# Four f32 projections turned into three f16 products each, with the value projection moved in front of queries and keys

**Trace summary.** One profiled execution on the slowest core, in us unless ns is written; L12 is line 12 of the kernel. 1 busy time (PEld: TensorE's weight loads), 2 busy tenths in 40 slices (PEclk: granted clock), 3 DMA queues, 4 the chain that ended last, 5 costly groups with the idle time before them and its releaser, 6 DMA issues. The chain is left out here.

```text
span 1955.0 us, 56065 instructions
## 1 busy us (share of the span) xinstructions
PE 1829.4 (94%) x24009; PEld 1306.5 (67%) x24009; DVE 1218.0 (62%) x1912; ACT 1327.1 (68%) x1676; POOL 1196.5 (61%) x603
## 2 busy tenths in 40 slices
PE   6879999999999999999999999999999988867898
PEld 3447777777777777777777777777767764345676
DVE  6986667666766676667666666666651123667752
ACT  5647776777677767776777777777778860677653
POOL 4537776777677767676777777777788980023112
PEclk9989999999999999999999999999999999988999
DMA  7300000000000000000000000000002200053324
GB/s 231 108 5 2 6 6 2 2 6 6 2 2 6 6 2 6 6 2 2 6 6 2 2 6 2 2 2 2 2 2 88 63 3 22 22 194 112 80 34 55
DMA packets 35457, 54.63 MB, mean 28 GB/s; under 512 B 3072, under 2 KB 19072, under 8 KB 35216
## 3 DMA queue, kind: packets, MB, share of 16 engines
q1 hardware_dynamic: 32528, 46.08, 7.3%
q0 software_dynamic: 2688, 4.98, 2.0%
HBM read 43.97 MB, written 6.03 MB: 26 GB/s over the span
## 5 line engine op out<-in xcount | busy, mean ns | idle before, releaser
L322 POOL TENSOR_TENSOR pl<-p,ph 128x1024 f16<-128x1024 f32 x512 | 1083.5, 2137 | 407.3 <-ACT ph L566 407.0
L638 DVE TENSOR_REDUCE cmx<-slot 128x2 f32<-128x1024 f32 x512 | 623.6, 1223 | 255.0 <-PE slot L370 254.6
L559 ACT ACTIVATE p<-slot 128x1024 f32<-128x1024 f32 x512 | 496.3, 1021 | 251.0 <-PE slot L386 250.9
L566 ACT ACTIVATE ph<-p 128x1024 f16<-128x1024 f32 x512 | 510.8, 1049 | 0.0
L411 PE MATMUL pv<-vt,ph 128*128 128x129 f16 x3072 | 387.8, 222 | 6.3 <-POOL pl L322 3.6
L413 PE MATMUL pv<-vt,pl 128*128 128x65 f16 x3072 | 371.0, 193 | 0.0
L411 PEld LDWEIGHTS pv<-vt,ph 128*128 128x128 f16 x3072 | 277.3, 97 | 112.0 <-issue 88.7
L359 PE MATMUL slot<-w_hl,store 128*128 128x128 f16 x4608 | 299.1, 219 | 0.3 <-ACT p L559 0.3
L359 PEld LDWEIGHTS slot<-w_hl,store 128*128 128x128 f16 x4608 | 276.3, 98 | 5.7 <-ACT p L559 0.7
L413 PEld LDWEIGHTS pv<-vt,pl 128*128 128x128 f16 x3072 | 279.1, 98 | 0.0
L347 PE MATMUL slot<-store,w_hl 128*128 128x256 f16 x1980 | 251.9, 273 | 0.3
(11 more groups left out here) (237 smaller groups left out, 2103.7 us busy)
## 6 DMA issues: line engine op xcount, KB each, us to landing
store<-in_ctxT SPq DMA_DIRECT2D x32, 384.0 KB, 3.6
store<-in_L_ffn_w_in SPq DMA_DIRECT2D x8, 1024.0 KB, 10.5
store<-in_L_ffn_w_out SPq DMA_DIRECT2D x8, 1024.0 KB, 12.7
store<-in_L_xattn_Wo SPq DMA_DIRECT2D x1, 2048.0 KB, 10.2
store<-in_L_xattn_Wq SPq DMA_DIRECT2D x2, 896.0 KB, 9.0
w_raw<-in_wk_pairs SPq DMA_DIRECT2D x8, 192.0 KB, 2.4
w_raw<-in_wv_pairs SPq DMA_DIRECT2D x8, 192.0 KB, 2.4
p<-in_x SPq DMA_DIRECT2D x4, 256.0 KB, 3.1
```

Source lines behind the costliest of these rows:

```text
L322: nc.gpsimd.tensor_tensor(PL[:, k % P_RING], p32[:, k % P32_RING], ph[:, k % P_RING], ALU.subtract).then_inc(pl_ready, 1)
L559: nc.scalar.activation(p32[:, k % P32_RING], W[:].rearrange("p h n -> p (h n)"), ACT.Exp, scale=EXP_SCALE).then_inc(exp_done, 1)
L566: nc.scalar.activation(ph[:, k % P_RING], p32[:, k % P32_RING], ACT.Copy).then_inc(ph_ready, 1)
L638: nc.vector.tensor_reduce(cmx[:, p % 2, :, 2 * (b % 2) + unit % 2, b // 2], W[:], X_AXIS, ALU.max).then_inc(m_red, 1)
```

**Timings so far.**

- time, median of 3 (lowest, highest): 1955.21 us (1955.11, 1958.23)
- profiled execution: time, span: 1957.09 us, 1955.0 us
- granted TensorE clock, mean: 0.984
- busy over the span: PE, DVE, ACT, POOL: 94%, 62%, 68%, 61%
- 1580 to 1600 us, last cycles of cross attention (4.57 us each): PE, DVE, ACT, POOL busy: 19.88, 3.41, 17.04, 18.62 of 20 us
- 1620 to 1640 us, projection with `Wo`: PE, DVE: 20.00, 2.06 of 20 us
- 1670 to 1680 us, query and key tiles: PE, DVE, ACT: 10.00, 8.78, 8.85 of 10 us
- first matmul behind cross attention: 1609.80 us

**Computes.**

```python
out = out.transpose(0, 2, 1, 3).reshape(B, Nq, INNER_DIM)      # cross attention, INNER_DIM = 1024
return out @ Wo + bo
...
q = (x @ Wq.T).reshape(B, S, H, Dh).transpose(0, 2, 1, 3)      # self attention, 512 x 512 weights
k = (x @ Wk.T).reshape(B, S, H, Dh).transpose(0, 2, 1, 3)
v = (x @ Wv.T).reshape(B, S, H, Dh).transpose(0, 2, 1, 3)
q = _rope_embed(q)
k = _rope_embed(k)
...
x = x + _L0_xattn_ref(_layernorm(x, axis=-1), ctx_768, ...)
x = x + _L0_attn_ref(_layernorm(x, axis=-1), ...)
x = x + _L0_ffn_ref(_layernorm(x, axis=-1), ...)
```

**Change tried.**

`Wo` of cross attention and `Wq`, `Wk`, `Wv` of self attention are split in f16 halves (256 times the weight, high and low). VectorE does it, in cycles 244 to 253 of cross attention, two of 20 pieces of 128x512 in each cycle, two operations a piece, at the end of its work in the cycle. ScalarE writes the high half of each turned tile (x16) and VectorE the low half, where VectorE made one f32 copy. Each product is then three f16 ones: high with high, high with low, low with high. The value projection comes ahead of the query and key tiles. `Wo` and the other weights are loaded later, since the halves need space of their own.

```diff
                 free(at)
                 sp.dma_start(k.x, a["x"][0].rearrange("(t p) d -> p t d", p=P)).then_inc(into["x"], 16)
-                at += PAIRS * D
+                at += 2 * PAIRS * D
...
+                def projection_weight(i):
+
+                    name, raw, halves, k = keep.projection_weights[i]
+                    if k == 0:
+                        dve.wait_ge(keep.loaded[name], 16)
+                        if i > 0:
+                            dve.wait_ge(keep.proj_w_split, i)
+                    nc.vector.tensor_scalar(halves[:, k, 0, :], raw[:, k, :], W_SCALE, None,
+                                            ALU.mult).then_inc(keep.proj_w_high, 1)
+                    dve.wait_ge(keep.proj_w_high, i + 1)
+                    nc.vector.scalar_tensor_tensor(out=halves[:, k, 1, :], in0=raw[:, k, :], scalar=W_SCALE,
+                                                   in1=halves[:, k, 0, :], op0=ALU.mult,
+                                                   op1=ALU.subtract).then_inc(keep.proj_w_split, 1)
...
                     row_and_weights(c, SB)
+                    at = 2 * (c - (BLOCKS - 2)) + len(keep.projection_weights)
+                    if 0 <= at < len(keep.projection_weights):
+                        projection_weight(at)
+                        projection_weight(at + 1)
...
-                pe.wait_ge(loaded["wo_x"], 16)
+                pe.wait_ge(keep.proj_w_split, PAIRS)
                 pe.wait_ge(o_turned_out, PAIRS)
                 for t in range(QT):
                     for k in range(PAIRS):
-                        i = nc.tensor.matmul(bank[4 + t][:], oT[:, k, t * P:(t + 1) * P], wo_x[:, k, :],
-                                             start=(k == 0), stop=(k == PAIRS - 1))
+                        for z, w in PRODUCTS:
+                            i = nc.tensor.matmul(bank[4 + t][:], oT[:, k, z, t * P:(t + 1) * P], wo_x[:, k, w, :],
+                                                 start=(k == 0 and z + w == 0), stop=(k == PAIRS - 1 and z == 1))
                     i.then_inc(y_ready, 1)
...
+                pe.wait_ge(keep.proj_w_split, w_ready["Wv"])
+                for t in range(QT):
+                    for k in range(DT):
+                        for z, w in PRODUCTS:
+                            i = nc.tensor.matmul(bank[4 + t][:], xT[:, k, z, t * P:(t + 1) * P], w_at["Wv"][:, k, w, :],
+                                                 start=(k == 0 and z + w == 0), stop=(k == DT - 1 and z == 1))
+                    i.then_inc(v_ready, 1)
                 for n, (name, m, _) in enumerate(TILES):
+                    if n < QT:
+                        pe.wait_ge(v_out, n + 1)
...
                     for k in range(DT):
-                        i = nc.tensor.matmul(bank[4 + n % 4][:], w_at[name][:, k, m * P:(m + 1) * P], xT[:, k, :],
-                                             start=(k == 0), stop=(k == DT - 1))
+                        for w, z in PRODUCTS:
+                            i = nc.tensor.matmul(bank[4 + n % 4][:], w_at[name][:, k, w, m * P:(m + 1) * P],
+                                                 xT[:, k, z, :], start=(k == 0 and z + w == 0),
+                                                 stop=(k == DT - 1 and w == 1))
                     i.then_inc(proj, 1)
...
-                pe.wait_ge(loaded["Wv"], 16)
                 pe.wait_ge(rope_done, 2 * DT)
-                for t in range(QT):
-                    for k in range(DT):
-                        i = nc.tensor.matmul(bank[4 + t][:], xT[:, k, t * P:(t + 1) * P], w_at["Wv"][:, k, :],
-                                             start=(k == 0), stop=(k == DT - 1))
-                    i.then_inc(v_ready, 1)
-                pe.wait_ge(v_out, QT)
...
+                for n in range(PAIRS):
+                    act.wait_ge(o_turned, n + 1)
+                    nc.scalar.activation(oT[:, n, 0, :], bank[n % 4][:], ACT.Copy, scale=KV_SCALE).then_inc(o_high, 1)
...
-                    dve.wait_ge(o_turned, n + 1)
-                    nc.vector.tensor_copy(oT[:, n, :], bank[n % 4][:]).then_inc(o_turned_out, 1)
+                    dve.wait_ge(o_high, n + 1)
+                    nc.vector.scalar_tensor_tensor(out=oT[:, n, 1, :], in0=bank[n % 4][:], scalar=KV_SCALE,
+                                                   in1=oT[:, n, 0, :], op0=ALU.mult,
+                                                   op1=ALU.subtract).then_inc(o_turned_out, 1)
```

More of the change, by code:

```diff
@@ L69 @@
 H_SCALE = 16.0
+X_SCALE = 16.0
+Y_DOWN = 1.0 / (KV_SCALE * W_SCALE)
+PROJ_DOWN = 1.0 / (X_SCALE * W_SCALE)
 TOP = 2
@@ L784, in self_attention @@
         ident = keep.ident
-        o_all, wo_x, bo, x, xn = keep.o_all, keep.wo_x, keep.bo, keep.x, keep.xn
+        o_all, wo_x, bo, x, xn = keep.o_all, keep.wo_x_halves, keep.bo, keep.x, keep.xn
         o_att = keep.o_att
-        xT = sb("xT", [P, DT, T])
-        w_at = {"Wq": keep.w_q, "Wk": keep.w_k, "Wv": keep.w_v}
+        xT = sb("xT", [P, DT, 2, T], F16)
+        w_at = {"Wq": keep.w_q_halves, "Wk": keep.w_k_halves, "Wv": keep.w_v_halves}
+        w_ready = {"Wq": PAIRS + DT, "Wk": PAIRS + 2 * DT, "Wv": PAIRS + 3 * DT}
         cos, sin, turn = keep.cos, keep.sin, keep.turn
@@ L803, in self_attention @@
         bank = [ctx.enter_context(nc.psum_tensor(f"bank{i}", [P, 512], F32)) for i in range(8)]
-        oT = o_all.rearrange("p a t n -> p a (t n)")
+        oT = keep.oT_halves
+        o_high, x_high = sem("o_high"), sem("x_high")
+        PRODUCTS = [(0, 0), (0, 1), (1, 0)]
         loaded = keep.loaded
@@ L898, in _ @@
                 pe.wait_ge(x_turned_out, DT)
+                pe.wait_ge(keep.proj_w_split, w_ready["Wv"])
[5 more added lines that the diff above has]
+                    i.then_inc(v_ready, 1)
                 for n, (name, m, _) in enumerate(TILES):
+                    if n < QT:
+                        pe.wait_ge(v_out, n + 1)
                     if m == 0:
-                        pe.wait_ge(loaded[name], 16)
+                        pe.wait_ge(keep.proj_w_split, w_ready[name])
                         pe.wait_ge(loaded["rope"], 48)
@@ L997, in _ @@
             def _(act):
+                for n in range(PAIRS):
+                    act.wait_ge(o_turned, n + 1)
+                    nc.scalar.activation(oT[:, n, 0, :], bank[n % 4][:], ACT.Copy, scale=KV_SCALE).then_inc(o_high, 1)
                 act.wait_ge(ln_step, LN_VAR)
                 nc.scalar.activation(rs[:, 1, :], rs[:, 0, :], ACT.Sqrt).then_inc(root, 1)
+                for d in range(DT):
+                    act.wait_ge(x_turned, d + 1)
+                    nc.scalar.activation(xT[:, d, 0, :], bank[d][:], ACT.Copy, scale=X_SCALE).then_inc(x_high, 1)
                 def high(n):
@@ L1012, in high @@
                     i.then_inc(act_spread, 1)
+                for t in range(QT):
+                    act.wait_ge(v_ready, t + 1)
+                    nc.scalar.activation(V[:, t, :, 0:DS], bank[4 + t].rearrange("p (h d) -> p h d", d=DS), ACT.Copy,
+                                         scale=KV_SCALE * PROJ_DOWN).then_inc(v_hi, 1)
                 for n, (_, _, slot) in enumerate(TILES):
                     act.wait_ge(proj, n + 1)
-                    nc.scalar.activation(qk[:, slot, :], bank[4 + n % 4][:], ACT.Copy).then_inc(proj_out, 1)
+                    nc.scalar.activation(qk[:, slot, :], bank[4 + n % 4][:], ACT.Copy,
+                                         scale=PROJ_DOWN).then_inc(proj_out, 1)
                     if n >= 1:
@@ L1019, in _ @@
                 high(2 * DT - 1)
[L1020 to L1023, removed]
                 def row(n):
@@ L1068, in _ @@
                     dve.wait_ge(y_ready, t + 1)
-                    nc.vector.tensor_tensor(x[:, t, :], x[:, t, :], bank[4 + t][:], ALU.add).then_inc(x1_ready, 1)
+                    nc.vector.scalar_tensor_tensor(out=x[:, t, :], in0=bank[4 + t][:], scalar=Y_DOWN, in1=x[:, t, :],
+                                                   op0=ALU.mult, op1=ALU.add).then_inc(x1_ready, 1)
                 layer_norm_rows(nc, dve, x, xn, stats, mv, rs, ln_step, root, lambda t: (x1_ready, t + 2))
                 for d in range(DT):
-                    dve.wait_ge(x_turned, d + 1)
-                    nc.vector.tensor_copy(xT[:, d, :], bank[d][:]).then_inc(x_turned_out, 1)
+                    dve.wait_ge(x_high, d + 1)
+                    nc.vector.scalar_tensor_tensor(out=xT[:, d, 1, :], in0=bank[d][:], scalar=X_SCALE,
+                                                   in1=xT[:, d, 0, :], op0=ALU.mult,
+                                                   op1=ALU.subtract).then_inc(x_turned_out, 1)
                 def low(n):
@@ L1084, in low @@
                     i.then_inc(dve_spread, 1)
+                for t in range(QT):
+                    dve.wait_ge(v_hi, t + 1)
+                    nc.vector.scalar_tensor_tensor(
```

(16 more changed lines are left out.)

**After the run.** The kernel now needs 0.73% more time.

The changed kernel takes 1972.26 us (median of 4 executions, 1971.85 to 1972.77) beside 1956.42 us of the kernel before: a ratio of 1.0073, 95% interval 1.006 to 1.0085. It is slower by about 16 us. The profiled execution has a span of 1971.0 us (before 1955.0) and a mean granted clock of 0.977 (before 0.984).

What follows compares the result with a forecast made beforehand. TensorE was to pace the projection with Wo, then VectorE the tiles; about 16 us gained behind cross attention, less about 15 for splits taking turns with GpSimd, gave 1 us faster: 1954 us, range 1942 to 1966.

Steps and rivals of the forecast that it cites:

- 16 us of gain: Behind cross attention: 6.9 us from the projection with Wo plus 10.1 up to the first head, minus 1.3 of added latency.
- The price: Last ten cycles of cross attention: VectorE's weight splits cost 1.3 to 2.2 us a cycle, 13 to 22 us, likeliest about 15.
- VectorE and GpSimd take turns: Cross attention: VectorE's splits and GpSimd's operations alternate; four a cycle add about 1.9 us to 4.27, at least 6.1 us.
- the strongest way to lose: Cross attention: VectorE's operations wait out a GpSimd operation nearly each time; cycle 7 us, splits cost 24 us, kernel 1963 us.
- Projection with Wo: Behind cross attention: f16 products take 20.8 us instead of 27.7, 6.9 saved; halves made in sequence add about 0.65 us latency.
- The 0.22 us for an f16 matmul: Projections: estimated upper time of one f16 matmul of 512 columns, against 0.19 us from a profile; three cost about 0.65 us.
- From the first projection to the first head: First query matmul to first head: 57.3 us becomes 47, 10 saved, with VectorE setting the pace at 3.86 us a period.
- The last halves: End of the query and key tiles: 1 us, counted within the 30 us that VectorE needs before the first head.
- The value projection in front: Start of the projections: 10.4 us of values, then about 6.6 us until VectorE starts, counted within the 47 us.

**Why the prediction was wrong.**

The forecast was no change clear of noise: 1954 us, 1942 to 1966. Measured were 1972 us, 16 slower. **The main cause:** the change lets VectorE split 20 pieces of weights in the last ten cycles of cross attention, with operations on SBUF that take turns with GpSimd's operation on SBUF, and VectorE's copies of the next values stand behind them. Ten cycles took 74.3 us instead of 45.7. With the same 40 operations reading PSUM instead, the kernel took 1941.1 us; with GpSimd's operation cut to 16 columns, 1938.4 us; and the kernel before, with only these 40 operations added, went up by 30 us. So the splits cost 28 us by the stages of the trace, 31 beside the run with the PSUM source (2 of them in value matmuls that met another clock) and 30 on top of the kernel before. Behind cross attention the forecast had 16 us of gain, and 12.1 came: -6.7 and +0.6 up to the first projection, -10.1 up to the first head, +3.6 and +0.5 from there. The price was 13 us too low and the gain 4 us too high. The weights are also loaded later in the change; that is not the cause, as the run with GpSimd's operation cut keeps it.

Point by point:

- *VectorE and GpSimd take turns.* Right, and it was read from one row of before: a split of 384 columns whose end came 0.41 us after GpSimd's operation should have ended, 1.23 us long where the shortest of its kind took 0.55. The Trainium skill, page "SBUF — State Buffer", section "Who interferes with whom", calls the port pair that the two engines share an exclusive lock that is held for a whole instruction. By that section a VectorE instruction with two SBUF inputs, or in a 2-port mode (which tensor_scalar can enter), contends with a GpSimd instruction that reads SBUF, as the one here does, and one with a single SBUF input outside these modes doesn't. The traces agree: two inputs from SBUF 2.50 us or 0.69, tensor_scalar 2.25 or 0.42, and with the f32 source in PSUM always 0.69 and 0.68. VectorE's two copies of the values, which read PSUM, took 0.41 to 0.43 us in all ten cycles.
- *The price, 13 to 22 us, likeliest 15.* This is the step that failed. It added the two engines' turns in a cycle, 4.27 + 1.9 us, and took the sum of 6.1 us, its own "at least", for the cycle's likely length (its lower edge of 1.3 us a cycle is even under that sum). The cycle came out as 7.43 us, above even the 7 us that the forecast named as the strongest way to lose. Two things were missing. The first is the wait at each link: the four operations are a chain, and GpSimd's next operation can get in between two of them, so that each may wait for a whole one: 2.25, 2.50, 2.34 and 2.49 us in one cycle. Over ten cycles the operations took 54.2 us where they need 22.2 with nobody beside them (2.2 a cycle, not 1.9), 32 us of wait. The second is what follows: VectorE's copies of the next values come late, TensorE stands still, and GpSimd gets nothing to do. In the next cycle, with GpSimd mostly idle, the splits hardly wait, but the cycle is still longer than 4.57 us, as TensorE's granted clock is down in it: 0.94 to 1.00 in the five cycles in which the splits wait long (43.3 us together), 0.55 to 0.71 in the five behind them (31.1 us), where five of before take 22.8. In the latter the splits wait 1.1 us at most, and VectorE waits for TensorE at their end. So about 8 of the 28.6 us that the ten cycles lost lie in cycles at the low clock; by another estimate, the same 705 matmul records were busy 54.0 us and not 45.4, 8.6 more. No run holds the clock fixed to part the two exactly.
- *Projection with Wo: 6.9 us less by f16 products, 0.65 more by the copy in two steps.* Right: that stretch went from 35.9 to 29.2 us. The 0.22 us for an f16 matmul, which was an estimate, measured 0.218 (20.9 us for 96), and three of them 0.65 us beside 0.87 for one f32 matmul.
- *From the first projection to the first head: 57.3 to 47 us.* Right in size (47.3), and in part by luck. VectorE's 3.86 us a tile set the pace, as read from the trace of before. But the values took 12.3 us instead of 10.4, since they began at half clock (granted 0.50 from 1677 to 1680 us); and from VectorE's start on the tiles to the first head it took 28.7 us instead of 30, since the first head did not wait for the last halves. The two nearly cancel.
- *The last halves: 1 us.* Mis-sized: they lie behind the first head and not in front of it. VectorE had two tiles' halves in front of the heads' maxima, 3.7 us behind the first head where they were 0.99 before, and the heads' first matmuls ran at half clock (1.68 us for 0.96). Together 3.6 us were given back. That the first matmuls come at half clock after TensorE has mostly waited is in this trace (granted 1.00 from 1718 to 1722 us with 1.3 of 4 us busy, then 0.52 to 1726 with 1.6 of 4, then 0.50).
- *The value projection in front.* The forecast counted it within the 10 us. Put back behind queries and keys, with all else as changed, the kernel took 1971.0 us (1.0070 of before, where the change has 1.0073): no difference measured. From the first projection to the first weighted sum of the heads it took 66.5 us in the old order, 68.1 in the new one and 74.5 before the change. So the f16 products bring the gain without the new order. That run met another clock in its first projections, so what the order alone is worth stays open within a few us.

With 12 of the 20 pieces split later, during the projection with Wo, where both VectorE and GpSimd are idle, the kernel took 1956.2 us, 0.9997 of before: the remaining 8 pieces cost 12.3 us in their four cycles, and that is as much as is won behind them (12.5 us from the first turned tile to the end).

**What to carry to other kernels.**

Before work is put on an engine that looks idle, ask what it shares with the busy ones: here VectorE was busy 17% of the stretch and GpSimd 93%, and an operation of VectorE with both inputs in SBUF, or a tensor_scalar from SBUF to SBUF, took up to 2.6 us for 0.7 and 2.35 for 0.42. The sum of both engines' work is a lower bound of the mean cycle (6.1 us here, 7.43 measured). For an upper one, let each link of a chain wait for a whole operation of the other engine; here the waits came to 3.2 us a cycle, where four whole operations are 8.5. What stands behind the chain in the same order pays too, and the clock after it. With a source in PSUM, or where the other engine is idle, the same operations cost no time that could be seen in this kernel.

**What the runs showed of the hardware that was not expected.**

- The wait for the other engine is inside the duration of VectorE's instruction: 2.25 to 2.5 us with no idle time in front. A group's mean (1.6 us) hides it; the spread of single durations shows it. GpSimd's operations show less: in the ten cycles a median of 2.30 us and at most 2.57, where the kernel before has 2.13.
- Such a pair of engines doesn't run evenly: cycles of 10.3, 6.5, 7.8, 6.0, 9.9, 6.8, 7.6, 5.9, 7.6 and 5.9 us followed one another with the same work in each.
- TensorE's granted clock was down behind the waits, not during them: 0.94 to 1.00 in the long cycles, 0.55 to 0.71 in those that followed.
- Reading PSUM made the scaled copy slower in itself (0.68 us instead of 0.42) and the kernel 31 us faster.
